# One-hots of the index table made column by column on VectorE in a decoder layer with top-2 experts

## The diff under test

The tile one-hots are no longer made in one VectorE instruction and multiplied by the token on GpSimd. VectorE makes each payload column of 39 elements with one instruction that compares and multiplies, with two per-partition scalars, and each of its 22 lane one-hots of 128 elements with one instruction that compares with one. The columns that VectorE makes in full come first, in pairs; the ten payload columns that go with ScalarE's one-hots come last. TensorE waits for each column in turn, and for the ten last payload columns once.

```diff
-        tf, rf = sb("tf", [P, 2 * B], F16), sb("rf", [P, 2 * B])
+        tf, rf = sb("tf", [P, 2 * B]), sb("rf", [P, 2 * B])
...
-        hot_t, pay = sb("hot_t", [P, 2 * B, TILES]), sb("pay", [P, 2 * B, TILES], F16)
+        pay = sb("pay", [P, 2 * B, TILES], F16)
...
-            pool.wait_ge(hot_t_done, 1)
-            pool.tensor_tensor(pay[:], hot_t[:], signed[:].rearrange("p k b -> p (k b)").unsqueeze(2)
-                               .to_broadcast([P, 2 * B, TILES]), ALU.mult).then_inc(pay_done, 1)
...
-            dve.tensor_tensor(hot_t[:], iotah[:, 0:TILES].unsqueeze(1).to_broadcast([P, 2 * B, TILES]),
-                              tf[:].unsqueeze(2).to_broadcast([P, 2 * B, TILES]), ALU.is_equal).then_inc(hot_t_done, 1)
-
-            for q in range(ACT_ONES, 2 * B, ONES):
-                dve.tensor_tensor(hot_r[:, q:q + ONES, :], iotah[:].unsqueeze(1).to_broadcast([P, ONES, P]),
-                                  rf[:, q:q + ONES].unsqueeze(2).to_broadcast([P, ONES, P]), ALU.is_equal)\
-                    .then_inc(row_ones, 1)
+            def payload(q):
+                return dve.tensor_scalar(pay[:, q, :], iotah[:, 0:TILES], tf[:, q:q + 1],
+                                         signed[:, q // B, q % B:q % B + 1], ALU.is_equal, ALU.mult)
+
+            for q in range(ACT_ONES, 2 * B):
+                payload(q)
+                dve.tensor_scalar(hot_r[:, q, :], iotah[:], rf[:, q:q + 1], None, ALU.is_equal).then_inc(row_ones, 1)
+            for q in range(ACT_ONES):
+                last = payload(q)
+            last.then_inc(pay_done, 1)
...
-            pe.wait_ge(pay_done, 1)
             for q in range(2 * B):
                 j = (q + ACT_ONES) % (2 * B)
                 if j == 0:
                     pe.wait_ge(act_ones, 1)
-                elif j >= ACT_ONES and (j - ACT_ONES) % ONES == 0:
-                    pe.wait_ge(row_ones, (j - ACT_ONES) // ONES + 1)
+                    pe.wait_ge(pay_done, 1)
+                elif j >= ACT_ONES:
+                    pe.wait_ge(row_ones, j - ACT_ONES + 1)
```

More of the change, by code:

```diff
@@ L1124, in expert_phase @@
         ti, ri = sb("ti", [P, 2 * B], mybir.dt.int32), sb("ri", [P, 2 * B], mybir.dt.int32)
-        tf, rf = sb("tf", [P, 2 * B], F16), sb("rf", [P, 2 * B])
+        tf, rf = sb("tf", [P, 2 * B]), sb("rf", [P, 2 * B])
         ACT_ONES = 10
-        ONES = (2 * B - ACT_ONES) // 2
         minus_r, apart = sb("minus_r", [P, ACT_ONES]), sb("apart", [P, ACT_ONES, P])
         hot_r = sb("hot_r", [P, 2 * B, P], F16)
-        hot_t, pay = sb("hot_t", [P, 2 * B, TILES]), sb("pay", [P, 2 * B, TILES], F16)
+        pay = sb("pay", [P, 2 * B, TILES], F16)
         signed, sign = sb("signed", [P, 2, B]), sb("sign", [P, B])
@@ L1158, in expert_phase @@
         small_in, b2_lo_in, y_part = sem("small_in"), sem("b2_lo_in"), sem("y_part")
-        b2_hi, b2_lo, hot_t_done, pay_done, dst_done = (
-            sem(n) for n in ("b2_hi", "b2_lo", "hot_t_done", "pay_done", "dst_done"))
+        b2_hi, b2_lo, pay_done, dst_done = (sem(n) for n in ("b2_hi", "b2_lo", "pay_done", "dst_done"))
         row_ones, act_ones, apart_done, minus_done, packed_done = (
```

## The program it belongs to

```python
logits = silu(t @ rw1 + rb1) @ rw2 + rb2        # t: 2048 tokens of 256
vals, idx = top_k(logits, 2)
w = softmax(logits where chosen, else -inf)
eh = silu(einsum('td,edh->teh', t, ew1) + eb1)  # 8 experts, 512 hidden
eo = einsum('teh,ehd->ted', eh, ew2) + eb2
y = t + einsum('te,ted->td', w, eo)
```

## Baseline

| | us |
|---|---|
| median of three | 577.78 |
| the profiled execution, its own time | 577.44 |
| its span | 575.4 |
| TensorE busy | 480.3 |
| VectorE busy | 364.2 |
| ScalarE busy | 267.0 |
| GpSimd busy | 168.8 |

### One profiled run, no edit

How to read it: one execution, slowest core, us unless ns; L and a number is a source line. 1 busy time by engine, 2 the same in 40 slices (tenths; PEclk the granted TensorE clock), 3 DMA queues, 4 the chain that set the end, 5 groups by cost and what they waited for, 6 DMA issues and landing times. The chain is left out here.

```text
span 575.4 us, 11991 instructions
## 1 busy us (share of the span) xinstructions
PE 480.3 (83%) x3828; PEld 334.5 (58%) x3829; DVE 364.2 (63%) x844; ACT 267.0 (46%) x689; POOL 168.8 (29%) x149
## 2 busy tenths in 40 slices
PE   1999889999989999989999997532988888888860
PEld 1555489565589565589565586421855565565540
DVE  5844786747786847775847469998554455445574
ACT  5355474255473255473254496342444334434530
POOL 0300241402141402150402031006445654555440
PEclk9999999999999999999999999955899999999995
DMA  8501000001001001000000355311212221222608
GB/s 331 206 0 38 1 1 32 7 1 37 38 0 36 0 0 36 38 0 0 0 0 1 118 213 163 129 43 28 60 49 68 65 64 64 62 72 59 209 13 292
DMA packets 15450, 37.05 MB, mean 64 GB/s; under 512 B 2877, under 2 KB 9166, under 8 KB 14272
## 3 DMA queue, kind: packets, MB, share of 16 engines
q1 hardware_dynamic: 10336, 25.14, 12.0%
q0 software_dynamic: 3744, 9.47, 5.5%
q10 hardware_dynamic: 1344, 2.10, 1.0%
HBM read 28.24 MB, written 9.37 MB: 65 GB/s over the span
## 5 line engine op out<-in xcount | busy, mean ns | idle before, releaser
L819 PE MATMUL pj<-up_h,up_f 128*128 128x512 f16 x480 | 111.0, 384 | 6.3 <-ACT down L310 3.0
L1263 ACT ACTIVATE hT<-h,b 128x128 f32<-128x128 f32 x156 | 44.5, 368 | 91.9 <-remote 67.6
L819 PEld LDWEIGHTS pj<-up_h,up_f 128*128 128x128 f16 x480 | 45.7, 99 | 63.9 <-ACT down L310 6.8
L1513 PE MATMUL h<-xt,up_h 128*128 128x128 f16 x624 | 72.5, 223 | 3.3 <-issue 3.1
L403 ACT ACTIVATE p<-sc,nm 128x128 f32<-128x128 f32 x128 | 45.3, 374 | 45.8 <-DVE nm L730 45.8
L1513 PEld LDWEIGHTS h<-xt,up_h 128*128 x624 | 53.0, 100 | 22.6 <-issue 8.3
L1513 PE MATMUL h<-xt,up_l 128*128 128x128 f16 x312 | 62.5, 223 | 3.9 <-issue 3.9
L263 POOL TENSOR_TENSOR pn<-p,inv 128x512 f32<-128x512 f32 x32 | 36.4, 1136 | 89.9 <-DVE inv L697 89.9
L1384 DVE COPY xt<-rank 128x512 f16<-128x512 f16 x39 | 16.5, 423 | 70.4 <-remote 64.6
L1223 POOL DMA_INDIRECT picked<-ys,dst_row x39 | 40.4, 1036 | 63.2 <-DVE ys L1398 57.9
L1214 POOL DMA_INDIRECT got<-rows,src_row x39 | 46.0, 1180 | 18.6 <-issue 12.1
(11 more groups left out here) (243 smaller groups left out, 1008.0 us busy)
## 6 DMA issues: line engine op xcount, KB each, us to landing
up_f<-in_ew SPq DMA_DIRECT2D x8, 1024.0 KB, 5.1
up_f<-picked SPq DMA_DIRECT2D x6, 512.0 KB, 6.0
rows<-row SPq DMA_DIRECT2D x4, 528.0 KB, 2.7
xg<-in_x SPq DMA_DIRECT2D x4, 512.0 KB, 3.5
up_l<-in_ctx SPq DMA_DIRECT2D x4, 512.0 KB, 4.9
v<-in_w SPq DMA_DIRECT2D x2, 1024.0 KB, 9.4
down<-in_w SPq DMA_DIRECT2D x1, 1024.0 KB, 12.2
down<-in_wc SPq DMA_DIRECT2D x1, 1024.0 KB, 14.9
```

What stands on the lines that cost most here:

```text
L819: last = pe.matmul(out, w(c), v(c), start=(i == 0), stop=(i == len(terms) - 1))
L1263: last = act.activation(hT[s][:, m, :], hb[s][:, m * P:(m + 1) * P], ACT.Silu, bias=b1[:, bass.ds(e * MC + m, 1)], scale=DOWN)
L1513: ins = pe.matmul(hb[s][:, m * P:(m + 1) * P], lhs, xt[s][:, x, :], start=(j == 0), stop=(j == 3 * KC - 1))
```

## Expected

One serial chain bounds the kernel: VectorE's one-hots, TensorE's index table, then the first gather. VectorE 5.4 us plus TensorE 0.42 makes 5.8 against 7.5, 1.7 us less: 576.1 us, between 575.0 and 578.3.

## Timing with the edit

The kernel needs nearly the same time, 0.42% more.

The kernel became slower: 580.34 us (median of 12, 579.64 to 582.03) against 577.98 us for the kernel before on the same chips (12 executions). The ratio is 1.0042, with a 95% interval of 1.003 to 1.0055, so 2.4 us more, between 1.7 and 3.2. The profiled execution took 580.2 us, with a span of 578.1 us against 575.4.

What follows compares the result with a forecast made beforehand.

Steps and rivals of the forecast that it cites:

- the price of the new instructions: VectorE's block before the first gather: 32 payload columns at 0.085 us plus 22 row columns at 0.12, 5.4 us.
- The rival with the rate: VectorE's new operation at one element per cycle: row column 0.19 us, VectorE 6.9 to 7.2, no change; within 0.2%: chance 0.32.
- The way to be slower: VectorE's short instructions do not overlap, at 0.18 and 0.22 us each: 10.6 us, kernel 581 us; slower: chance 0.08.
- The stretch is serial: VectorE one-hots, TensorE index table, then first gather: everything behind waits, so all 1.7 us saved reaches the end.
- TensorE kept up column by column: TensorE summing the index table: only its last 10 matmuls remain after the payload, 0.42 us against 0.88 for 21.
- GpSimd's product did hold up VectorE: Second hot_r instruction in the kernel before: held up by GpSimd's product, the pair taking 5.24 us, not near 3.2.

## Review

### Why the prediction was wrong

It forecast 576.1 us, faster by 1.7 us. Measured were 580.34 us against 577.98, slower by 2.4 us. The forecast gave "slower" a chance of 0.08.

**The main cause: 86 per-partition scalars at 0.06 us each.** A per-partition scalar is a value that an instruction reads from memory for each of the 128 partitions, in place of a constant. The change replaces three wide VectorE instructions and GpSimd's product, which read these values as broadcast tensors, by 54 short ones on VectorE. 32 of them read two per-partition scalars and 22 read one. Compares that differed in nothing but their scalars started 0.08 us apart with two constants, 0.14 with one scalar and 0.20 with two (39 wide), and 0.10, 0.16 and 0.22 us at 128 wide. 32 x 0.20 + 22 x 0.16 is 9.9 us, and the trace has 10.07; before, the three instructions took 6.62 us. With the payload columns alone put in, and the lane one-hots left wide, the kernel took 580.13 us against 577.4 (ratio 1.0051), so the payload, with its two scalars a column, is where the time goes: 6.50 us for 32 columns, in place of 1.46 us for `hot_t` and 2.1 us in which GpSimd's product held VectorE up. The lane columns change little, 3.5 us (22 x 0.16) for the 3.15 us that the two wide instructions take when nothing holds them up.

**The step that failed: the price of the new instructions.** The prediction put 0.085 us on a payload column, from instructions of the same 39 elements with two constants, and 0.12 us on a lane column, from a cast without any scalar. The scalars were not in the rows that it took. That made 5.4 us for VectorE instead of 10.07, an error of 4.7 us. 86 x 0.06 = 5.2 us of scalars accounts for it, less 0.6 us by which its prices lay above those measured without scalars (0.08 and 0.10 us).

**The rival with the rate was a misreading.** The prediction's own doubt was the rate. It saw two 256-wide f32 instructions, with two scalars each, take 0.73 us together, took 0.37 us for each as a rate, and so put 0.19 us on a lane column and left a payload column at 0.085: no change, near 577.6 us. The length of one such record stands in the list of the kernel before (busy us, mean ns, idle us):

```profile
L480 DVE TENSOR_SCALAR xn<-x,mv,rstd_up 128x256 f32<-128x256 f32 x8 | 2.9, 410 | 0.1
```

So the two start 0.73 - 0.41 = 0.32 us apart. The 128-wide f32 form with two scalars was measured 0.26 us apart, of which 0.12 are the scalars; 128 elements more thus cost 0.06 us, about 0.5 ns each: a fast rate with a fixed cost on top. The row of one width could not show that by itself, but it was the row with the right kind of operands. Scaled by width, the fixed cost shrank with the element count in the estimate; at 39 and 128 wide it was measured as the same 0.06 us a scalar. Hence this rival, too, was too low.

**The way to be slower was the right size for the wrong reason.** The prediction's way to end slower took short instructions as not overlapping at all, each as long as its record of 0.18 or 0.22 us, and came to 10.6 us for VectorE and 581 us for the kernel. That this lies near the outcome is luck. The instructions do overlap: records of 0.29 us start 0.20 us apart, and records of 0.17 us with two constants 0.08 us apart. The block came out at 10.07 us because of the scalars.

**What held.** The stretch is serial: the block from the first of these instructions to the reading of the table became 3.15 us longer and the span 2.7 us longer (the stretch had begun 0.39 us earlier). TensorE kept up column by column and had ten matmuls left, 0.49 us (0.42 forecast) instead of 0.88. GpSimd's product did hold up VectorE: in the kernel before, the second wide lane instruction took 3.71 us and the first 1.62; with no product beside them both took 1.62 us. The removal of the product thus gave back 2.1 us, and that of `hot_t` 1.4 us, as the prediction had it. With the lane columns alone put in and the product left on GpSimd, the hold-up stayed and the time did not change (578.04 against 577.4 us, ratio 1.0012, interval 0.9996 to 1.0028).

An estimate from these spacings: with constants in place of all scalars the block would take 32 x 0.08 + 22 x 0.10 = 4.8 us. With the 0.68 us that lay between the block's end and the reading of the table, that is 5.5 us in place of 7.60, and the change would have won about 2.1 us. It is not a version that computes the same, and it wasn't run.

### What to carry to other kernels

Price a short VectorE instruction by its fixed parts before its width: here some 0.07 us for being there (an estimate: with constants 39 f16 elements took 0.08 us and 128 took 0.10, so the elements of the narrow one are near 0.01), 0.06 us for each per-partition scalar, and only then its elements. Trading one wide instruction with a broadcast operand for n narrow ones with scalars pays only where the elements saved are worth more than n times that; a 39-element column with two scalars costs 0.20 us of which the elements are the smallest share. And take prices from rows that have the same kinds of operands, not just the same width: two instructions of unequal width with the same operands show rate and fixed cost apart.

### What the runs showed of the hardware that was not expected

- A per-partition scalar costs VectorE 0.06 us an instruction, and two cost 0.12: 0.08, 0.14 and 0.20 us apart at 39 f16 elements, 0.10, 0.16 and 0.22 at 128, and 0.14 and 0.26 at 128 f32 elements with none and with two.
- The hold-up between VectorE and GpSimd works in both directions, and the one behind waits until the other's instruction has ended. GpSimd's product takes 2.28 us when it is ahead, as in the kernel with the lane columns alone put in. In the kernel before it took 3.60 us: it began while the first wide lane instruction ran (388.06 to 389.6) and lost 1.3 us to it, and then the second one lost 2.1 us to the product. With the lane columns alone put in, the 128-wide compare that started with the product lost the same way, with one tensor input and one scalar (2334 ns instead of 243). The Trainium skill's "SBUF — State Buffer", section "Who interferes with whom", has this rule: a VectorE instruction with two SBUF inputs contends with a GpSimd instruction that reads SBUF, and so does one in a two-port mode; the first to issue has the shared ports for its whole length, and the other waits. With it the wide lane instructions agree, which have two inputs (3.71 us instead of 1.62). For the compare with one tensor input the rule asks for a two-port mode, and no run here shows which mode it was in.
